# Delta-rule chain: decayed state on ScalarE, mask and addition in four VectorE operations, wide turning of X0, two weight loads moved

## The diff under test

ScalarE writes lamS = lam^16 S4 for each chunk after the first, as soon as S4 is there. VectorE's mask over 128x128 and its addition over 128x128 become four operations, one for each 8 columns of the 32: PSUM times a mask column (one value a partition), plus lamS. X0 gets a layout of its own (zN and xb, 32 columns a batch, of which 16 are cleared), so that one matmul turns a group for all four batches: 4 matmuls a chunk in place of 16. The loads of fh1 and fh2 are issued behind the reload of U. The substitution takes its operands already cut into chunks.

```diff
+        xb = sb("xb", [P, NT, D])
+        lamS = sb("lamS", [P, NB, 32])
...
@@ sync_program
-            e.wait_ge(fs_ok, 1)
-            e.wait_ge(fs_late, 1)
-            e.dma_start(fh1[:, :, :], w["h1T"].rearrange("(k p) f -> p k f", p=P)).then_inc(ld_ffn, 16)
-            e.dma_start(fh2[:, :, :], w["h2T"].rearrange("(k p) f -> p k f", p=P)).then_inc(ld_ffn, 16)
...
                 e.dma_start(aN[:, 4 * h:4 * h + 4, :],
                             u_scr[2 * h:2 * h + 2].rearrange("b (n p) d -> p (b n) d", p=P)).then_inc(u_in[h], 16)
+            e.wait_ge(fs_ok, 1)
+            e.wait_ge(fs_late, 1)
+            e.wait_ge(u_in[0], 16)
+            e.wait_ge(u_in[1], 16)
+            e.dma_start(fh1[:, :, :], w["h1T"].rearrange("(k p) f -> p k f", p=P)).then_inc(ld_ffn, 16)
+            e.dma_start(fh2[:, :, :], w["h2T"].rearrange("(k p) f -> p k f", p=P)).then_inc(ld_ffn, 16)
...
+        X0 = (zN, xb)
+
+        def X0_of(i):
+            return X0[i][:, :, :].rearrange("p j (b t) -> p b j t", b=NB)[:, :, :, 0:C]
...
@@ pool_delta
+            for a in X0:
+                e.memset(a[:, :, :].rearrange("p j (b t) -> p j b t", b=NB)[:, :, :, C:], 0.0).then_inc(pool_init, 1)
...
@@ act_delta
-            e.copy(chunks(X[:, 0, :], J_DVE, NJ), chunks(X_ps[0], J_DVE, NJ)).then_inc(v_sb, 1)
+            e.wait_ge(pool_init, 3)
+            e.copy(X0_of(1), chunks(X_ps[0], J_DVE, NJ)).then_inc(v_sb, 1)
...
-            for a in range(2):
-                e.copy(chunks(X[:, a, :], 0, J_DVE), chunks(X_ps[a], 0, J_DVE)).then_inc(fs_sb, 1)
+            e.copy(X0_of(0), chunks(X_ps[0], 0, J_DVE)).then_inc(fs_sb, 1)
+            e.copy(chunks(X[:, 1, :], 0, J_DVE), chunks(X_ps[1], 0, J_DVE)).then_inc(fs_sb, 1)
+            for j in range(1, NJ - 1):
+                e.wait_ge(ch_ss, 4 * j)
+                e.activation(lamS[:, :, :], S4[:, :, :], ACT.Copy, scale=pwt[:, C - 1:C]).then_inc(ch_l, 1)
...
@@ dve_delta
                 e.wait_ge(ch_s, j + 1)
-                t3 = tmp[:, 0:NB * 32].rearrange("p (b c) -> p b c", b=NB)
-                done(e.tensor_tensor(t3, ps[:, 4:8, 0:32], K("hm32").unsqueeze(1).broadcast_to([P, NB, 32]), ALU.mult))
-                e.scalar_tensor_tensor(S4[:, :, :], S4[:, :, :], pwt[:, C - 1:C], t3, ALU.mult, ALU.add).then_inc(ch_ss, 1)
+                if j:
+                    e.wait_ge(ch_l, j)
+                for h in range(4):
+                    c = slice(DH * h, DH * h + DH)
+                    own = K("hm32")[:, DH * h:DH * h + 1]
+                    if j:
+                        i = e.scalar_tensor_tensor(S4[:, :, c], ps[:, 4:8, c], own, lamS[:, :, c], ALU.mult, ALU.add)
+                    else:
+                        i = e.tensor_scalar(S4[:, :, c], ps[:, 4:8, c], own, None, ALU.mult)
+                    i.then_inc(ch_ss, 1)
...
@@ pe_delta
-                for b in range(NB):
-                    for g in range(4):
-                        q = slice(32 * g, 32 * g + 32)
-                        c0 = b * S + j * C
-                        m = e.matmul(ps[32 * b:32 * b + C, g, 0:32], X[q, 0, c0:c0 + C], cst[q, CONST["ident"][0] + 32 * g:CONST["ident"][0] + 32 * g + 32],
-                                     start=True, stop=(j == 0))
+                for g in range(4):
+                    q = slice(32 * g, 32 * g + 32)
+                    eye = cst[q, CONST["ident"][0] + 32 * g:CONST["ident"][0] + 32 * g + 32]
+                    m = e.matmul(ps[:, g, 0:32], X0[j // J_DVE][q, j % J_DVE, :], eye, start=True, stop=(j == 0))
                 if j:
-                    e.wait_ge(ch_ss, j)
+                    e.wait_ge(ch_ss, 4 * j)
```

More of the change, by code:

```diff
@@ L199, in decoder @@
         lam_pw = sem("lam_pw")
+        ch_l = sem("chain_decayed_state")
+        lamS = sb("lamS", [P, NB, 32])
         tanh_k = sem("tanh_k")
@@ L373, in substitute @@
             nj = j1 - j0
-            Xc = [a.rearrange("p (b j t) -> p b j t", b=NB, t=C) for a in rhs]
             n_done = base
@@ L382, in substitute @@
                         e.wait_ge(count, n_done - 1)
-                    e.tensor_tensor(t4, pairs, Xc[a][:, :, j0:j1, s:s + 1].broadcast_to([P, NB, nj, n]),
+                    e.tensor_tensor(t4, pairs, rhs[a][:, :, :, s:s + 1].broadcast_to([P, NB, nj, n]),
                                     ALU.mult).then_inc(count, 1)
@@ L388, in substitute @@
                     e.wait_ge(count, n_done - 1)
-                    row = Xc[a][:, :, j0:j1, s + 1:]
+                    row = rhs[a][:, :, :, s + 1:]
                     i = e.tensor_tensor(row, row, t4, ALU.add)
@@ L404, in pool_delta @@
             e.wait_ge(n_sb, 2 * N_LAGS)
-            substitute(e, pool_step, 0, (X[:, 0, :], X[:, 1, :]), prod.rearrange("p s c -> p (s c)"), J_DVE, NJ).then_inc(fs_late, 1)
+            substitute(e, pool_step, 0, (X0_of(1), chunks(X[:, 1, :], J_DVE, NJ)), prod.rearrange("p s c -> p (s c)"), J_DVE, NJ).then_inc(fs_late, 1)
             e.wait_ge(tanh_k, 2)
@@ L452, in act_delta @@
                 e.activation(kd[q, :, :], kd[q, :, :], ACT.Copy, scale=sc[q, 11:12]).then_inc(kd_ok, 1)
+            e.wait_ge(lam_pw, 1)
             e.wait_ge(fs_ok, 1)
-            for a in range(2):
-                e.copy(chunks(X[:, a, :], 0, J_DVE), chunks(X_ps[a], 0, J_DVE)).then_inc(fs_sb, 1)
+            e.copy(X0_of(0), chunks(X_ps[0], 0, J_DVE)).then_inc(fs_sb, 1)
[3 more added lines that the diff above has]
+                e.activation(lamS[:, :, :], S4[:, :, :], ACT.Copy, scale=pwt[:, C - 1:C]).then_inc(ch_l, 1)
         def dve_delta(e):
@@ L501, in dve_delta @@
             e.wait_ge(n_sb, 2 * N_LAGS)
-            substitute(e, v, steps["n"], X_ps, tmp, 0, J_DVE).then_inc(fs_ok, 1)
+            substitute(e, v, steps["n"], [chunks(a, 0, J_DVE) for a in X_ps], tmp, 0, J_DVE).then_inc(fs_ok, 1)
             steps["n"] += 4 * (C - 1) - 1
@@ L1359, in decoder @@
         mb = sb("mb", [32, 2, 3, P], BF16)
-        xb = sb("xb", [P, NT, D])
         bq8 = sb("bq8", [P, 1])
```

## What the kernel has to compute

```python
lam = sigmoid(lam_logit)
beta = eta * (1.0 - lam) / d
def step(S, inp):                      # per head, S is 8 x 8
    k_t, v_t, q_t = inp
    S = lam * S
    u = beta * (v_t - jnp.einsum('kv,k->v', S, k_t))
    S = S + k_t[:, None] * u[None, :]
    o = jnp.einsum('kv,k->v', S, q_t)
    return (S, o)
...
y = static_out + o_dyn                 # then a layer norm, and one more with the residual
```

## The kernel as it stood

| | before |
|---|---|
| median of 3 runs | 516.3 us (515.6 to 519.02) |
| profiled execution | 516.71 us, span 514.9 us |
| TensorE busy (matmul) | 318.0 us, 62% |
| VectorE busy | 276.9 us, 54% |
| ScalarE busy | 151.7 us, 29% |
| GpSimd busy | 106.9 us, 21% |
| mean granted TensorE clock | 0.779 |

### Profiler output for the unedited kernel

One profiled execution on the slowest core, in us unless ns is written; L12 is line 12 of the kernel. 1 busy time (PEld: TensorE's weight loads), 2 busy tenths in 40 slices (PEclk: granted clock), 3 DMA queues, 4 the chain that ended last, 5 costly groups with the idle time before them and its releaser, 6 DMA issues.

```text
span 514.9 us, 8248 instructions
## 1 busy us (share of the span) xinstructions
PE 318.0 (62%) x3191; PEld 204.4 (40%) x3191; DVE 276.9 (54%) x832; ACT 151.7 (29%) x260; POOL 106.9 (21%) x133
## 2 busy tenths in 40 slices
PE   1920034560459707089349975368868858999992
PEld 0520023350348505078227754213434434444462
DVE  2599863327655895046187876768767145200005
ACT  4795000000135301135112016103647724311110
POOL 0069991002300000867800000340000000000000
PEclk9975555555559955679859996855999997999997
DMA  9998023021000010161100006150130000000001
GB/s 141 238 193 222 1 87 109 5 39 46 0 1 0 2 71 0 51 171 29 30 16 0 2 2 92 21 71 4 35 31 1 3 1 0 1 1 0 1 1 41
DMA packets 33543, 22.67 MB, mean 44 GB/s; under 512 B 6151, under 2 KB 31119, under 8 KB 33312
## 3 DMA queue, kind: packets, MB, share of 16 engines
q1 hardware_dynamic: 32576, 21.07, 19.1%
q0 software_dynamic: 928, 1.06, 0.7%
HBM read 16.17 MB, written 5.13 MB: 41 GB/s over the span
## 4 chain that ended last, share of the span: by engine, by line
PE 51%; DVE 27%; DMA 7%; issue 7%; POOL 3%; ACT 2%; SPq 1%; DVEq 1%; POOLq 0%; ACTq 0%
PE ps L1738 11%; PE ps L1458 4%; DVE S L513 3%; PE ps L1493 3%; DVE work L383 3%; PE ps L1180 3%; PE ps L529 3%; PE ps L352 2%; PE ps L1481 2%; DVE ps L390 2%; POOL y_tok L978 2%; PE ps L561 2%; PE ps L864 2%; DMA W<-in_W0T 2%; PE ps L550 2%
## 5 line engine op out<-in xcount | busy, mean ns | idle before, releaser
L1738 PE MATMUL ps<-work,arena 128*128 128x512 f32 x128 | 55.1, 592 | 0.0
L1560 ACT ACTIVATE work<-ps 128x512 f32<-128x512 f32 x64 | 36.3, 598 | 36.9 <-PE ps L1481 36.7
L1613 DVE TENSOR_REDUCE mS<-ps 128x2 f32<-128x512 f32 x64 | 40.2, 681 | 11.4 <-PE ps L1458 11.3
L352 PE MATMUL ps<-cst,xNe 128*128 128x128 f32 x40 | 10.4, 411 | 56.5 <-DVE xNe L325 56.5
L361 ACT COPY xT<-ps 128x512 f32<-128x512 f32 x10 | 5.9, 586 | 133.8 <-PE ps L352 133.8
L336 DVE TENSOR_TENSOR zN<-ps,xNe 128x512 f32<-128x512 f32 x4 | 2.8, 692 | 63.3 <-PE ps L1747 59.7
L1738 PEld LDWEIGHTS ps<-work,arena 128*128 128x128 f32 x128 | 24.3, 190 | 30.6 <-issue 30.4
L352 PEld LDWEIGHTS ps<-cst,xNe 128*128 128x128 f32 x40 | 6.7, 170 | 59.6 <-issue 37.5
L383 POOL TENSOR_TENSOR work<-arena,work 128x480 f32<-128x480 f32 (+14 forms) x30 | 23.2, 792 | 28.7 <-DVEq L499 28.7
L542 PE MATMUL ps<-cst,work 32*16 32x32 f32 x512 | 9.9, 230 | 30.9 <-ACT work L456 27.6
L1764 ACT ACTIVATE work<-ps,fsc 128x512 f32<-128x512 f32 x16 | 10.3, 687 | 45.9 <-PE ps L1738 45.9
(11 more groups left out here) (295 smaller groups left out, 758.4 us busy)
## 6 DMA issues: line engine op xcount, KB each, us to landing
w<-in_w SPq DMA_DIRECT2D x1, 1792.0 KB, 17.3
w<-in_w SPq DMA_DIRECT2D x2, 896.0 KB, 9.8
xs_scr<-zero SPq DMA_DIRECT2D x1, 1354.5 KB, 13.9
arena<-xs_scr SPq DMA_DIRECT2D x3, 451.5 KB, 4.8
arena<-in_h1T SPq DMA_DIRECT2D x1, 1024.0 KB, 5.9
arena<-in_h2T SPq DMA_DIRECT2D x1, 1024.0 KB, 7.9
work<-in_b SPq DMA_DIRECT2D x1, 896.0 KB, 4.4
k_scr<-work SPq DMA_DIRECT2D x4, 192.0 KB, 2.5
```

Of the source, the lines that this page charges most:

```text
L352: nc.tensor.transpose(ps[:, banks[h], (n % 4) * P:(n % 4 + 1) * P], src[:, n, :], K("ident")).then_inc(xt_ps, 1)
L1560: e.activation(Pb[:, t % 8, :], ps[:, lbank(t), :], ACT.Exp).then_inc(ap_sb, 1)
L1613: e.tensor_reduce(mS[:, b % 2, 4 * hp + f:4 * hp + f + 3:2], ps[:, SBANK[s % 3], :].rearrange("p (h k) -> p h k", h=2), AX.X, ALU.max, neg ...
L1738: i = e.matmul(ps[:, j % 8, :], wt[:, k, m * P:(m + 1) * P], src[:, blk, k, :], start=(k == 0), stop=(k == 3))
```

## On the chip

Faster: a run takes 3.3% less time than it did.

The kernel after takes 499.99 us (median of 4 runs, 498.08 to 502.0), the one before 516.06 us; the ratio is 0.9665 with a 95% interval of 0.9616 to 0.9715. The forecast was 498 us in a range of 492 to 506 us. The profiled executions span 514.9 and 496.3 us.

A forecast was written before the change was run, and what follows sets the result against it. It took the serial chain of 16 chunks, where TensorE and VectorE only answer each other, to count one to one in the time: 516.3 - 11.7 - 5.8 - 1 + 0.5 = 498.3 us; forecast 498 us, range 492 to 506.

The forecast's parts named there:

- these 11.7 us would vanish: VectorE's addition L513 in the chain: 11.7 us of excess over clean additions vanish, as new additions take PSUM with SBUF.
- The instruction supply: TensorE in the chain: instructions arrive late, 7.6 us; the wide turning, 36 matmuls a step for 48, gains 5.5 to 6.
- the 34 matmul records a microsecond: TensorE's rate from 90 to 110 us; 72 records a step need 2.1 us, about what the step takes anyway.
- perhaps 1 us of disturbance: FFN loads moved out of the chain, to idle DMA far ahead of use: no change but this; 0.5 us added.
- The four pieces: VectorE's state update: four operations take 0.55 to 0.7 us against 0.68 for mask and addition; 1 us gained in all.
- GpSimd and ScalarE: Beside the chain: GpSimd ready for chunk 8 at about 72 us, asked at about 75; ScalarE's product isn't waited for.

## Review

### Why the prediction was right, and which of its terms missed

**The main cause.** Most of the gain comes from VectorE no longer waiting for GpSimd inside the serial chain. Before, 15 additions of the state took 17.1 us where 15 clean ones of 0.36 us take 5.4: 11.7 us of waiting. After, no piece waits: all take 241 to 250 ns, with GpSimd as busy as before. That two operands in SBUF beside a working GpSimd are the cause is shown by the kernel after with a mask and then a plain addition of two SBUF tensors: 14 additions took 14.1 us again, 9.9 of them waiting, and it ran 507.27 us for 499.99. Once GpSimd was done, each took 0.30 us. The page "SBUF — State Buffer" of the Trainium skill, section "Who interferes with whom", has the rule: a VectorE instruction with two SBUF inputs contends with a GpSimd instruction that reads SBUF, one with at most one SBUF input and outside the two-port modes doesn't. The traces agree: the plain addition took 7.36 us, and the mask right before it, with one operand in PSUM, 0.29 us. This step of the prediction, that these 11.7 us would vanish, was right in mechanism and size.

**The instruction supply.** The second part are gaps in which TensorE waited for its own instructions, 7.93 us before and none of 0.1 us after. The prediction put them at 7.6 us, with the right cause (too many tiny matmuls a step), and counted 5.5 to 6 us as gained by the wide turning; all came. With the wide turning alone the gaps fell by 6.64 us to 1.29, and the kernel took 510.22 us. With everything changed but the loads they fell by 5.48 us to 2.45, so that term was about right, and what it lacked is the part that only the moving of the loads took away. The argument for it was weak all the same: it took the 34 matmul records a microsecond of a stretch in which TensorE kept standing as the supply, and found the need of the new step (2.1 us) about as long as the step. The traces show it better in packets of instructions, which the view of DMA lists: in 26 us of the chain before seven came, 0.11 MB in all, some 256 instructions each, and there were seven gaps. That is one packet every 3.8 us on average where TensorE stood for them; 48 matmuls a step use one up in 3.0 us, 36 in 4.1 us. The page "Runtime: NRT & Kernel Launch" of the Trainium skill, section "Instruction fetch mechanics", says that instructions are refilled in blocks of 16 KiB (256 instructions), which the seven packets of 0.11 MB agree with, and that the refill is hidden because instructions are issued more slowly than they come; with tiny matmuls the measurement says otherwise, and it decides.

**The two parts are not independent.** With the new state update alone the waiting went, but the gaps grew from 7.93 to 10.92 us: a faster chain uses up its instructions sooner. The kernel took 510.28 us. In the chain, the turning alone gave 6.20 us and the state update alone 8.25 us; together, with the loads left in their old place, they gave 15.63 us, more than the sum of 14.45. That is one profiled execution of each, and the gap beside the loads alone differs between them by more than this (1.29 to 3.82 us); the grown gaps are the stronger sign. The prediction treated each as a fixed sum, which did no harm here because both were changed.

**The loads.** The prediction held that moving the two loads out of the chain would change nothing but for "perhaps 1 us of disturbance", and added 0.5 us for it. That was wrong for the chain: with the two loads of 1 MB put back beside it, one gap of 2.45 us returned in it, and the chain took 38.24 us for 35.53. While DMA was full of weights, 8 us passed between two packets of instructions, for some 4 us elsewhere in that chain. In the time of the whole kernel this was 501.26 us for 499.99, which the spread of the runs doesn't tell apart: a gain from moving the loads is not shown there.

**The four pieces.** They were put at 0.55 to 0.7 us against 0.68 us of mask and addition, a gain of 1 us in all, from a row of two 128x32 operations that took 0.33 us together. They took 0.72 us (243 ns for the mean piece), and the step went from 2.24 to 2.30 us: a loss of 0.9 us over 15 steps. That is the term with the wrong sign. Where GpSimd is idle two operations are faster: with mask and plain addition, and all else as in the kernel after, the steps behind GpSimd's work took 2.19 us.

**GpSimd and ScalarE.** GpSimd had to be done with chunk 8 before the faster chain asked for it, forecast at 72 and 75 us. Its substitution ended at 70.74 us, and chunk 8 was asked for at 72.8 us: in time, by 2 us. ScalarE's product was ready 1 us before it was wanted.

**The sum.** 11.7 and 7.9 us, less 0.9 us for the pieces, are 18.7; the chain became 18.34 us shorter and the profiled span 18.6. The forecast's own sum was 18.0 us, and part of that nearness is luck: the gaps gave 2.1 us more than it counted, and the pieces 1.9 us less. By medians the gain is 16.1 us: the four runs of the kernel after lie between 498.08 and 502.0 us, and the profiled one is the fastest of them.

### What to carry to other kernels

In a serial chain, look for an operation whose duration varies while its shape doesn't (here 0.36 to 9.41 us), and at what GpSimd does at these moments; leaving one operand in PSUM removes the wait, even where that takes four operations for one. Count the instructions of tiny matmuls against their supply, here some 256 every 3.8 us, and compare the time in which a step uses them: four tiles turned by one wide matmul pay through the count, though it is busy longer (406 ns for 230 of a small one). When one such limit is removed, forecast the next one anew at the higher speed.

### What was not expected of the hardware

- VectorE's addition did not wait for one GpSimd operation but for a whole stream. In the kernel with mask and plain addition, from 59.78 us on, 14 GpSimd operations of 0.50 to 0.72 us began before it ended, 7.36 us later. Where GpSimd's operation stood alone (2.16 us, from 77.22 in the kernel before), VectorE's addition, begun 1.2 us later, ended 0.15 us behind it. What lets the addition in at last was not tried.
- Instructions came in packets of 16 KB, 3.8 us apart on average while TensorE stood for them, and each showed as one gap, mostly of 0.6 to 1.25 us; beside or right behind full DMA the gap was 1.3 to 3.8 us. What sets the 3.8 us stays open: single packets of the kernel after, which had no gaps, were 3.3 us apart.
- A VectorE operation on 128x32 from PSUM, four in a row without waits, took 0.72 us, the mask on 128x128 from PSUM 0.29 us: here the count costs, not the elements.
